# VectorE takes 22 rows of a first recurrence ahead of a q/k stage, and one weight load moves back in its queue

**Trace summary.** One profiled execution on the slowest core, in us unless ns is written; L12 is line 12 of the kernel. 1 busy time (PEld: TensorE's weight loads), 2 busy tenths in 40 slices (PEclk: granted clock), 3 DMA queues, 4 the chain that ended last, 5 costly groups with the idle time before them and its releaser, 6 DMA issues.

```text
span 2443.6 us, 70820 instructions
## 1 busy us (share of the span) xinstructions
PE 2359.7 (97%) x29120; PEld 2045.0 (84%) x29120; DVE 1905.7 (78%) x3291; ACT 1413.9 (58%) x2649; POOL 1771.4 (72%) x1696
## 2 busy tenths in 40 slices
PE   7749999999999999999999999999999999899999
PEld 6538888888888888888888888888888888788888
DVE  4777888889888989898989898989898788632221
ACT  4846666666666666666666666666665554323232
POOL 2488988998787878787878888888888862332222
PEclk9889999999999999999999999999999999999999
DMA  4221202121212121211111121212121111000000
GB/s 126 64 66 31 67 25 66 27 65 27 65 27 63 26 64 28 60 31 55 37 51 41 50 42 50 42 50 41 46 39 46 29 36 64 1 9 17 9 17 18
DMA packets 238914, 105.02 MB, mean 43 GB/s; under 512 B 218129, under 2 KB 227089, under 8 KB 234129
## 3 DMA queue, kind: packets, MB, share of 16 engines
q1 hardware_dynamic: 170880, 83.13, 12.5%
q10 hardware_dynamic: 67584, 17.05, 3.0%
q0 software_dynamic: 144, 0.52, 0.1%
HBM read 61.08 MB, written 39.58 MB: 41 GB/s over the span
## 4 chain that ended last, share of the span: by engine, by line
PE 93%; POOL 2%; issue 2%; ACT 1%; DVE 1%; DMA 1%; SPq 0%; POOLq 0%; ACTq 0%; DVEq 0%
PE psW L888 15%; PE psA L755 15%; PE psB L755 15%; PE psS L755 12%; PE psO L878 11%; PE psT L858 5%; PE psW L960 4%; PE psR L869 3%; PE psR L803 2%; PE psA L960 2%; PE psB L960 2%; PE psR L960 2%; PE psS L960 2%; PE psR L809 1%; POOL solve L289 1%
## 5 line engine op out<-in xcount | busy, mean ns | idle before, releaser
L1417 DVE SCALAR_TENSOR_TENSOR conv<-psA,taps_v,conv 128x496 f32<-128x496 f32 (+2 forms) x768 | 546.6, 712 | 11.2 <-ACT conv L1175 0.7
L1453 DVE SCALAR_TENSOR_TENSOR acc<-psW,rstd,acc 128x256 f32<-128x256 f32 x1024 | 424.1, 476 | 119.7 <-PE psW L888 73.2
L289 POOL TENSOR_TENSOR solve<-solve,step_tmp 128x62 f32<-128x62 f32 (+17 forms) x496 | 443.2, 894 | 38.9
L1417 DVE SCALAR_TENSOR_TENSOR conv_half<-psS,taps_qk,conv_half 128x496 f32<-128x496 f32 (+2 forms) x648 | 460.9, 711 | 8.3 <-ACT conv_half L1183 0.6
L287 POOL TENSOR_TENSOR step_tmp<-solve 128x62 f32<-128x62 f32 (+17 forms) x496 | 411.7, 830 | 32.0
L888 PE MATMUL psW<-wo_hi,y_halves 128*128 128x256 f32 x2048 | 399.5, 292 | 3.6 <-DVE acc L1453 3.6
L649 POOL TENSOR_TENSOR rstd<-ms,half 128x8 f32<-128x8 f32 x128 | 209.5, 1637 | 231.3 <-ACT ms L1210 231.3
L888 PEld LDWEIGHTS psW<-wo_hi,y_halves 128*128 128x128 f32 x2048 | 316.4, 190 | 4.2 <-DVE acc L1453 4.1
L878 PE MATMUL psO<-mixbuf,vtok 128*128 128x128 f32 x2048 | 285.7, 283 | 27.0 <-issue 25.0
L878 PEld LDWEIGHTS psO<-mixbuf,vtok 128*128 128x128 f32 x2048 | 256.0, 192 | 46.3 <-issue 30.9
L888 PE MATMUL psW<-wo_lo,y_halves 128*128 128x256 f32 x1024 | 290.5, 284 | 0.0
(11 more groups left out here) (283 smaller groups left out, 5545.7 us busy)
## 6 DMA issues: line engine op xcount, KB each, us to landing
prods_d<-rows ACTq DMA_DIRECT2D x128, 130.0 KB, 2.7
solve<-prods_d SPq DMA_DIRECT2D x16, 1040.0 KB, 4.8
mix_d<-solve SPq DMA_DIRECT2D x16, 1024.0 KB, 3.9
mixbuf<-mix_d SPq DMA_DIRECT2D x128, 112.0 KB, 2.9
wvz_in<-in_w_vz SPq DMA_DIRECT2D x16, 516.0 KB, 3.9
wqk_in<-in_w_qk SPq DMA_DIRECT2D x16, 260.0 KB, 3.2
acc<-in_x SPq DMA_DIRECT2D x8, 512.0 KB, 7.1
wo_in<-in_w_o SPq DMA_DIRECT2D x16, 256.0 KB, 4.2
```

The costliest lines, as they stand in the source:

```text
L289: lambda: eng.tensor_tensor(rows_, rows_, tmp, ALU.subtract))
L1417: return dve.scalar_tensor_tensor(d, s, w[:, TAPS - 1 - j:TAPS - j], d, ALU.mult, ALU.add)
L1453: last = dve.scalar_tensor_tensor(acc[:, quad + q, :], psWv[:, q, :], rstd[:, u // NV % 2, par, q:q + 1], acc[:, quad + q, :], ALU.mult, A ...
```

**Old kernel.**

- median of 3 runs: 2447.49 us (2445.65 to 2448.99)
- the profiled execution: time, span: 2445.37 us, 2443.6 us
- TensorE busy, share of the span: 97%
- GpSimd / DVE / ScalarE busy: 72% / 78% / 58%
- share of TensorE in the chain that ended last: 93%

**Task.**

```python
def step(state, inp):
    q_t, k_t, v_t, b_t, d_t = inp
    state = state * d_t[..., None, None]
    Sk = jnp.einsum('bhi,bhij->bhj', k_t, state)
    delta = (v_t - Sk) * b_t[..., None]
    state = state + jnp.einsum('bhi,bhj->bhij', k_t, delta)
    o = jnp.einsum('bhi,bhij->bhj', q_t, state)
    return (state, o)
...
o = jax.lax.scan(step, ...)
y = o * silu(z)
y = y * rsqrt(mean(y * y) + 1e-06) * norm_w
out = y @ W_out.T
```

**Patch.** DVE's share of the first recurrence begins at row 22 instead of row 17, so that it does 22 rows of the second value head. In DVE's program these rows now stand before the four windows of the third head's q/k stage instead of behind them, behind the rest of W_out's split and the first v convolution. SyncE issues the load of the fourth head's q/k weights behind that of the first mix matrix, instead of ahead of the second head's products and the first mix matrix's store.

```diff
-        FIRST_SPLIT = 18
+        FIRST_SPLIT = 23
...
             load_decays(1)
-            load_qk(3)
             products(NCH)
             sp.wait_ge(solve_chain, 1 + DECAYED)
             load_prods(1)
...
             load_mix_parts(0)
+            load_qk(3)
             for i in range(NKH - 1):
...
             stage1(5, NCH - 5)
-            stage1(NCH, AT_ONCE)
+            stage1(NCH, NCH)
+            help_solve(0)
+            stage1(2 * NCH, AHEAD)
             dve.wait_ge(wvz_ready, 4)
             wo_rest()
             conv_v(0, 0)
-            help_solve(0)
             run_periods(dve, period)
```

**Forecast.** It took TensorE to bound the kernel nearly everywhere, but here to wait 24.33 us for the first mix matrix. Gains of 1 plus 3 us, less 1 for the cold restart, gave 2444.5 us, between 2440 and 2450.

**After the run.** Run time stayed within half a per cent, up by 0.29%.

The changed kernel took 2453.14 us (median; 2450.36 to 2457.88) against 2446.99 us for the kernel before, run beside it: a ratio of 1.0029, 95% interval 1.0020 to 1.0037, so 6 to 7 us slower.

A forecast was written before the change was run, and what follows sets the result against it.

The forecast's parts named there:

- the length of DVE's rows: On DVE, from row 23 at 133.7: 17 rows took 154.4 to 172.1; five more at about 1.4 make some 25 us.
- TensorE is free for the matrix 5.2 us after the first v convolution: On TensorE: free for the mix matrix 5.2 us after that point before (159.56 against 154.4), so now near 183.
- GpSimd's side: In the first recurrence: ten shorter operations save about 4 us, and GpSimd's 2.13 us wait for DVE goes.
- That the matrix would land 6 us earlier: First head's mix matrix: lands some 6 us earlier, near 178; with TensorE busy, only 1 of these is left.
- The windows, the rest of W_out and the v convolution: On DVE behind its rows: take 19.1 us as before, so they end near 177.6 or a little later.
- the 1 us set aside for a cold restart: On TensorE at the third head's windows: it restarts cold, for which 1 us is taken off the gain.
- The clock behind the matrix: TensorE comes from work, runs first slots at full clock: about 1.2 us a projection, some 3 us before DVE limits it.
- The moved load: The later load of the q/k weights is needed only at the seventh slot and costs nothing.
- The rival that was named: TensorE, fed in bursts by DVE, stays at lower clock through the windows, two 3 us longer each: 2451 us; slower, 0.18.
- The sum: Whole kernel: 1 us from the earlier matrix plus 3 from the clock, less 1 for the cold restart.

**Why the prediction was wrong.**

It forecast 2444.5 us (2440 to 2450) and no measurable change; the kernel became 0.29% slower, 2453.14 us.

**The main cause.** DVE's 22 rows now stand ahead of the third head's q/k windows, and they ran at GpSimd's pace: 30.8 us. Everything that TensorE needs before it can use the mix matrix comes behind them. The matrix is no longer what TensorE waits for; DVE is. Counted from the end of GpSimd's row 23, the first product with the matrix came 59.4 us later and not 50.2. TensorE waited 26.7 us for DVE's convolution behind these rows. With GpSimd's half of the rows left out, DVE did its own in 19.4 us and the kernel took 2438.94 us (one run, which leaves out that half's work, so its time is no fair comparison); with both halves on DVE and all the work kept, it needed 26.3 us and the ratio to before fell from 1.0029 to 1.0013. With the 22 rows put back behind the windows the ratio was 1.0014, so the new order is about half of the loss. The moved weight load alone gave 0.9998.

**The step that failed first: the length of DVE's rows.** The prediction took the 17.7 us of the 17 old rows and added five at 1.4 us, 25 us in all. The old 17 rows were short because of where they lay: DVE began them four rows behind GpSimd, so that each of its operations met a shorter one of GpSimd's, and the last ones met almost none (0.27 us for 112 elements). Begun together, the two engines stay within a row of each other to the end, and nearly every operation of DVE lasts as long as GpSimd's (0.44 and 0.49 us for 112 elements). The same 17 rows took 23.5 us; 1.7 of that is GpSimd's split of weights, which now falls beside one of them (2.44 us for an operation where its neighbours took 0.75). The term was 5.8 us too small.

The Trainium skill says of this, on the page "SBUF — State Buffer", section "SBUF: two separate sides", that a DVE operation with two SBUF inputs and a GpSimd operation that reads SBUF share one pair of ports under an exclusive lock, held for a whole instruction, while the other fully blocks. The traces agree: with GpSimd's half left out, one operation of 0.41 us took 2.48 us beside a GpSimd operation of 2.53 us, and ended 0.27 us behind it. The convolutions, which have one input in PSUM and one in SBUF, took 0.69 to 0.73 us beside GpSimd and without it.

**The second step: "TensorE is free for the matrix 5.2 us after the first v convolution".** It was 9.3 us (186.4 to 195.7), 4.1 more. Of these about 2.6 are a wait that transfers caused. The products of the second head's last window are stored behind the SiLU of the third head's first one, in ScalarE's order; once DVE delayed that SiLU, a 1040 KB load, the matrix's own store (11.2 us and not 3.9) and the stores of rows (9.14 us and not 2.9) met, and TensorE waited for a store. The prediction had not followed ScalarE's order. The other 1.6 or so are the clock: the two projections in front of the matrix took 2.86 and 1.71 us, where they had taken 1.59 and 1.37. Taking the collision away, by storing those products ahead of the SiLU, brought TensorE to the matrix only 1.7 us earlier and nothing in the timed runs (2452.39 us, 1.0033): the same two projections then took 2.90 and 2.56 us.

**What held.** GpSimd's side: the time from row 23 to the scaling that finishes the matrix shrank by 6.7 us (38.5 to 31.8), and 6 were forecast. That the matrix would land 6 us earlier held only without the collision, where its loads went out 6.7 us earlier; in the changed kernel they went out 4.9 us later than before. The windows, the rest of W_out and the v convolution took 19.3 us against the 19.1 read off before, so that the 1 us set aside for a cold restart was hardly needed there. The clock behind the matrix: TensorE came from work, and the stretch from the first matrix product to the first W_out product shrank from 17.8 to 14.9 us, the 3 us of the forecast. So 9.2 us later at the matrix became 6.2 us later at W_out. The moved load cost nothing.

**The rival that was named** (TensorE stays at the lower clock through the windows, 2451 us) came nearest in time, but by luck: the windows themselves took 16.4 us (167.13 to 183.54), as before (16.3). The slow projections behind them did cost, about 1.6 us.

**The sum.** By the prediction's terms the matrix product should have come 25 + 19.1 + 5.2 = 49.3 us after row 23; it came at 59.4: 5.8 from the rows' length, 4.1 from the way to the matrix, 0.2 from the rest. Before, it had come at 50.2, so it was 9.2 us later; less the 3.0 of clock this leaves 6.2 us. The medians differ by 6.15, but that the two agree is luck, since the traces show further losses that this sum leaves out. The two profiled executions lie 12.5 us apart: 2.6 us up to row 23, these 6.2, and 3.4 at the pause below, with 0.3 left over. They are the slowest of the changed kernel's ten runs and one faster than the median before.

**What stays open.** TensorE pauses without any wait that the profile shows, in the middle of the sums of squares near 309 us (317.6 in the changed kernel), at the same instruction in the traces:

```profile
317.63 1.74 issue
319.38 0.60 PE psR L869 x27
319.98 2.00 PE psO L878 x8
321.98 2.56 PE psW L888 x12
```

This is the changed kernel's chain. In the kernel before the pause was 1.20 us, and the product with W_out behind it took 1.42. From the pause to the end of the second projection behind it this place took 10.3 us in the changed kernel and 6.9 before, so 3.4 more. The other kernels with 22 rows and all their work lost 1.5 to 1.9 us there, with pauses of 1.47 us (three) and of 1.20 us (the one in which SyncE stores the matrix ahead of the products' load, where the product with W_out took 2.57). With the load alone moved, and with GpSimd's half left out, nothing was lost (1.20 and 1.42 us). So the length of the pause alone doesn't decide it. What makes the pause, and what makes the clock fall behind it, wasn't tried, and no timed run isolates it. It may be why the kernel with the 22 rows put back behind the windows is 3.4 us slower with a W_out product that comes only 1.2 us later. Nor do the timed runs resolve the 1.7 to 2.6 us that the traces show for the collision, and no run has the new order with the old 17 rows.

**What to carry to other kernels.**

Before a chain of dependent row operations is shared between DVE and GpSimd, price DVE alone on all of it: here DVE did both halves in 26.3 us, and the two engines side by side, half each, took 30.8 (29.1 without the split of weights that fell among them). When a helper's work is moved ahead of another chain, add its whole length to that chain first, with durations from a stretch where the same neighbours work, and then look for what other engines issue in program order behind the delayed step: a store that waits behind a SiLU carried the delay to a load on a third engine. A wait taken out of the chain is worth only the distance to the next one, here 1.7 us of a 9.14 us store.

**What the runs showed of the hardware.**

- DVE operations with both inputs in SBUF, beside GpSimd operations of like length, took GpSimd's length: 0.70 us for 220 elements against 0.39 alone. Alone they follow 0.16 us plus about 1.02 ns per element, from 0.19 us at 31 elements to 0.62 at 440 (worked out from these rows). Two engines on half a row each were slower than one on the whole row (30.8 us against 26.3 for the 22 rows).
- Convolution taps (one input in PSUM) were not slowed by the same neighbour: 0.69 to 0.73 us beside GpSimd's operations and without them.
- A 130 KB store of rows, with a 1 MB load and a 1 MB store under way, took 9.14 us from issue to landing instead of 2.9.
- After work that DVE fed in bursts and a wait of 2.97 us, up to 187.67, for ScalarE's rows, TensorE's granted clock was not kept: the projections at 189.30 took 2.86 and 1.71 us, while six matmuls of the same kind took 1.40 us from 196.59 on. The granted clock around them, in the profile's windows (time; PE busy; ... PEclk as the third figure from the end):

```profile
180.00:185.00 5.00, 3.33 (x122) 2.43 (x110) 4.96 (x9) 3.95 (x8) 3.12 (x3) 1.00 0.87 289
185.00:190.00 5.00, 2.33 (x66) 2.07 (x67) 1.39 (x2) 1.40 (x3) 4.84 (x3) 0.59 0.49 84
190.00:195.00 5.00, 5.00 (x20) 4.00 (x19) 1.83 (x3) 2.00 (x4) 4.28 (x2) 0.73 0.68 114
195.00:200.00 5.00, 5.00 (x30) 4.22 (x29) 3.81 (x7) 3.31 (x7) 0.00 (x0) 1.00 0.49 74
```
